# Two attention blocks on one core: the max matmul ahead of the score in even chunks

**Profile.** One profiled execution on the slowest core, in us unless ns is written; L12 is line 12 of the kernel. 1 busy time (PEld: TensorE's weight loads), 2 busy tenths in 40 slices (PEclk: granted clock), 3 DMA queues, 4 the chain that ended last, 5 costly groups with the idle time before them and its releaser, 6 DMA issues.

```text
span 601.3 us, 12767 instructions
## 1 busy us (share of the span) xinstructions
PE 561.1 (93%) x4210; PEld 341.2 (57%) x4210; DVE 448.1 (75%) x774; ACT 346.5 (58%) x664; POOL 459.8 (76%) x226
## 2 busy tenths in 40 slices
PE   3979999999999999899997999899999999999995
PEld 3645544566665565466664566456666556555454
DVE  4387897777778898777786688878777788887534
ACT  2614565765566555856664555675566555666681
POOL 1603888987887878987887687889788887989891
PEclk9998988999999999999998899899999999999999
DMA  7431223123333421233331332312233532233002
GB/s 295 104 82 28 54 54 70 37 72 72 71 71 115 91 61 28 64 89 72 71 72 58 89 72 64 77 47 56 60 72 72 140 72 53 68 103 78 19 19 89
DMA packets 25236, 44.80 MB, mean 75 GB/s; under 512 B 5968, under 2 KB 16208, under 8 KB 25168
## 3 DMA queue, kind: packets, MB, share of 16 engines
q1 hardware_dynamic: 25168, 43.94, 29.2%
HBM read 4.33 MB, written 2.10 MB: 11 GB/s over the span
## 4 chain that ended last, share of the span: by engine, by line
PE 69%; DVE 16%; issue 5%; ACT 3%; POOL 2%; DMA 1%; DVEq 0%; SPq 0%; POOLq 0%; ACTq 0%
PE score_t L849 18%; PE acc L890 17%; PE score_q L866 16%; PE misc L918 10%; DVE max_part L643 8%; PE acc L907 5%; DVE rden L663 4%; POOL psums L492 2%; ACT probs L589 2%; DVE qk L723 1%; DVE xs L685 1%; DMA bs<-in_bias 1%; DVE acc L671 1%; PE score_t L918 1%; ACT ws_hi L566 1%
## 5 line engine op out<-in xcount | busy, mean ns | idle before, releaser
L643 DVE TENSOR_REDUCE max_part<-score_q 128x1 f32<-128x512 f32 x512 | 329.4, 678 | 111.5 <-PE score_q L866 109.2
L589 ACT ACTIVATE probs<-score_t 128x512 f32<-128x512 f32 x496 | 280.4, 597 | 200.5 <-PE score_t L849 185.4
L492 POOL TENSOR_TENSOR psums<-psums,probs 128x1024 f32<-128x1024 f32 x148 | 352.6, 2382 | 15.8 <-ACT probs L589 0.9
L866 PE MATMUL score_q<-k_stack,q_stack 96*128 96x512 f32 x512 | 209.2, 423 | 15.6 <-DVE max_part L643 14.9
L849 PE MATMUL score_t<-q_stack,k_stack 97*128 97x512 f32 x496 | 215.2, 436 | 7.1 <-ACT probs L589 4.2
L492 POOL TENSOR_TENSOR psums<-probs 128x1024 f32<-128x1024 f32 x32 | 76.4, 2387 | 92.7 <-ACT probs L589 92.1
L849 PEld LDWEIGHTS score_t<-q_stack,k_stack 97*128 97x128 f32 x496 | 94.3, 191 | 83.9 <-issue 37.2
L890 PE MATMUL acc<-probs,v_now 128*32 128x256 f32 x2048 | 139.9, 391 | 0.0
L866 PEld LDWEIGHTS score_q<-k_stack,q_stack 96*128 96x128 f32 x512 | 99.0, 194 | 51.6 <-DVE max_part L643 33.8
L890 PEld LDWEIGHTS acc<-probs,v_now 128*32 128x32 f32 x2048 | 54.2, 110 | 65.8 <-issue 38.0
L663 DVE RECIPROCAL rden<-acc 128x128 f32<-128x128 f32 x62 | 58.5, 947 | 11.6 <-PE acc L907 11.6
(11 more groups left out here) (116 smaller groups left out, 394.0 us busy)
## 6 DMA issues: line engine op xcount, KB each, us to landing
q_stack<-qk_hi SPq DMA_DIRECT2D x64, 128.0 KB, 2.3
k_stack<-qk_hi SPq DMA_DIRECT2D x64, 128.0 KB, 2.3
attn<-head_out SPq DMA_DIRECT2D x124, 64.0 KB, 2.0
q_stack<-qk SPq DMA_DIRECT2D x32, 128.0 KB, 2.3
k_stack<-qk SPq DMA_DIRECT2D x32, 128.0 KB, 2.4
v_now<-v_next SPq DMA_DIRECT2D x6, 512.0 KB, 2.9
xs<-in_x SPq DMA_DIRECT2D x4, 512.0 KB, 6.9
probs<-in_w SPq DMA_DIRECT2D x4, 512.0 KB, 7.2
```

What stands on the lines that cost most here:

```text
L492: nc.gpsimd.tensor_tensor(total, probs[:, 0, :] if a == 1 else total, probs[:, a, :], ALU.add).then_inc(sum_done, 1)
L589: nc.scalar.activation(probs[:, c, HALF * u:HALF * u + HALF], score_bank(i, h, c, u)[:, :], ACT.Exp, scale=SCALE).then_inc(exp_done, 1)
L643: nc.vector.tensor_reduce(max_part[:, h % 2, k:k + 1], score_q[(UNITS * h + k) % MAXBANKS][:, :], AX_X, ALU.max, negate=True).then_inc(max ...
L866: nc.tensor.matmul(score_q[g % MAXBANKS][:, :], q_stack[0:PARTS, slot, P * c:P * c + P], k_stack[0:PARTS, slot, HALF * u:HALF * u + HALF], ...
```

**Old kernel.**

| | before |
|---|---|
| median of 3 runs | 600.41 us (599.9 to 602.67) |
| the profiled execution: time / span | 603.07 us / 601.3 us |
| TensorE matmul busy | 561.1 us (93%) |
| TensorE weight load busy | 341.2 us (57%) |
| VectorE busy | 448.1 us (75%) |
| ScalarE busy | 346.5 us (58%) |
| GpSimd busy | 459.8 us (76%) |
| granted TensorE clock, mean | 0.979 |

**Reference program.**

```
x = x + conv_attention(group_norm(x))        # layer 0
x = x + token_attention(group_norm(x))       # layer 1
# both: q, k, v = 1x1 projections of x (256 channels), with biases
#       p = softmax(q k^T / sqrt(32)) over 1024 tokens, per head
#       out = 1x1 projection of (p v), with a bias
```

**Patch.** In the even chunks, `score` stood ahead of the max matmul of its half and now stands behind it, as in the odd chunks. A pair of chunks, S for a score and M for a max matmul, was S M S M, M S M S and is M S M S, M S M S. The work and the waits of each instruction stay the same.

```diff
                     for c in range(CHUNKS):
                         for u in range(HALVES):
 
-                            if c % 2 == 0:
-                                score(i, h, c, u)
                             for ahead, k in max_pieces(first, h, c, u):
                                 if h + ahead < HEADS:
                                     score_for_max(i, h + ahead, k)
                                 elif not last:
                                     score_for_max(i + 1, h + ahead - HEADS, k)
-                            if c % 2 == 1:
-                                score(i, h, c, u)
+                            score(i, h, c, u)
```

**After the run.** Change in run time: -0.41%.

| | before | after |
|---|---|---|
| median of 20 executions each, run side by side | 601.28 us (599.66 to 603.83) | 598.61 us (597.23 to 602.24) |
| ratio, 95% interval | | 0.9959 (0.9945 to 0.9972) |
| profiled execution, time / span | 603.07 / 601.3 us | 602.11 / 600.3 us |
| mean granted TensorE clock in the profiled execution | 0.979 | 0.979 |

The kernel became 0.41% faster, 2.7 us. The profiled execution of the changed kernel is one of its slowest: its 602.11 us lies near the top of its range. This gave the first hint: at the same mean clock, 0.979, the two kernels lie 1.0 us apart, and the first value products start at 57.41 us before and 56.27 us after, so that 1.0 us was there before the heads began. (The mean granted clock is the share of TensorE's full clock, 1.0 at full speed.)

The account below looks back on a forecast made before the run. TensorE, busy 93% of the span, was taken to bound the kernel. A 9 us loss from later exponentials against 5 us back through VectorE gave net 4 us slower: 604 us, range 597 to 611.

Parts of the forecast that it names:

- The rival named beside the forecast: VectorE's head start pays in all 31 waiting heads (10 us), new exponential waits lose 5 us: 595 us; chance of faster 0.20.
- The 0.41 us gap behind the value products: In front of a pair's first score: the gap stays whichever matmul comes first, so the max matmul fills none of it.
- The loss of 0.3 us in 30 pairs, 9 us: In pairs with nothing between their chunks, the odd chunk's first score waits about 0.3 us longer for the even score's exponential.
- The 5 us back through VectorE: VectorE starts a pair's first reduction 0.33 us sooner, shrinking the backlog TensorE's weight loads wait for in some 15 heads.

**Why the prediction was wrong.**

Forecast were 604 us and a loss of 4 us; measured were 598.61 us against 601.28 us, 0.41% faster. The time lay inside the range, the direction was wrong. The rival named beside the forecast, a gain because VectorE's head start pays more than the later exponentials cost, is not what made the kernel faster either: gain and loss of the schedule nearly cancel.

**The main cause of the outcome was not in the forecast: the granted clock.** TensorE was granted 1.2 GHz instead of 2.4 GHz in a few short stretches, and one such stretch cost 1.36 us (the same instructions of the changed kernel took 5.55 us in one execution and 4.19 us in another). In 64 executions of the kernel before, the mean clock (1.0 at full speed) was never above 0.985, with a median time of 601.98 us at 0.979 and 600.10 us at 0.980 to 0.985. The changed kernel had 0.986 to 0.989 in 21 of 28, with a median of 598.38 us. At 0.979 it took 602.05 us, no less than before. The forecast took its sum from a profiled execution as if its clock were fixed, and so put a change of the clock at nothing without a reason.

**The 0.41 us gap behind the value products stays whoever comes first: right.** It stands in front of a max matmul now, at the same length.

**The loss of 0.3 us in 30 pairs, 9 us: right in its mechanism, too large.** Chunks 0 to 5 grew by 3.4 us in all. The number of pairs was about right: 24 of those that can be compared grew, each by 0.08 to 0.24 us, 0.16 us in the mean. The step that failed is the size of the delay: the even score was taken to slip its exponential by 0.33 us. In a pair read in both traces it does slip by 0.32 us (230.04 minus 229.72), but as the second matmul behind the gap it is answered sooner. Its exponential starts 0.58 us behind it (230.62 minus 230.04), against 0.67 us where it came first (231.25 minus 230.58). So the wait grew from 0.34 to 0.57 us only, and in bare heads of the last iteration the pair of chunks 2 and 3 grew from 3.18 to 3.34 us.

**The 5 us back through VectorE: right in its mechanism, 3.0 us in size.** VectorE's first reduction in the pair starts 0.23 us sooner, not 0.33 us (0.52 us behind the pair's first matmul instead of 0.75 us). With chunk 4 alone reordered, the second reciprocal starts 0.81 us behind the value products instead of 1.20 us, and chunk 7's max matmul waits 0.58 us instead of 0.98 us; chunks 6 and 7 gain 4.4 us in all. With chunk 6 alone reordered the kernel took 602.10 us, and chunks 6 and 7 lost 0.6 us. Gain and loss together leave +0.4 us, and -0.1 us in a second trace of the changed kernel: the schedule is worth nothing that can be measured, where a loss of 4 us had been forecast.

**Why the clock falls less often.** That it hangs on the order is shown: with chunk 4 alone reordered the clock was 0.991 in four of six executions and 0.982 and 0.984 in the others, and the kernel took 594.89 us; with chunks 0 and 2 alone it was 0.970 to 0.984, below 0.979 in six of 12 against three of 64 of the kernel before, and the kernel took 604.70 us; with chunk 6 alone 0.976 to 0.985. The order in chunk 4, which shortens TensorE's waits for VectorE, raises the clock; the one in chunks 0 and 2, which lengthens its waits for the exponential, shows no clock above that of the kernel before. By the Trainium skill ("TensorE: Matmul & The Clock Gate", A second HAM failure mode: psum-queue depth-cycling), frequent short idle times between groups of matmuls made the clock of one kernel swing between its two levels. The traces agree in part only. In one trace of the kernel before, the low stretch at 237 us came straight behind two waits of chunk 7 for VectorE, of 1.22 and 0.62 us; with chunk 4 alone reordered these waits were 0.82 and 0.62 us, and the clock stayed at its upper level. But in another trace of the kernel before the same two waits, 1.22 and 0.62 us, stood at the same place and no fall came. In the changed kernel waits of 0.84 and 0.62 us stood ahead of a fall at 380 us in one trace, and of 0.83 and 0.62 us ahead of none in the other. So the two waits alone do not decide it, and that shorter waits are what makes the falls rarer is not shown; what tips the clock in one execution and not in another stays open, as does which stretches are missing in the executions at 0.988, none of which was traced. Reordering chunk 4 in the first iteration only gave a clock of 0.990 and 596.4 to 597.1 us in four of twelve executions, 0.985 in one, and 0.979 or less in seven.

**What to carry to other kernels.**

Look at the mean granted clock of every execution before a difference of half a per cent is explained, and compare times at equal clocks: a profile that falls on another clock than most executions shows a time that most of them do not take. Equal mean clocks do not make all times equal, though: with chunks 0 and 2 alone reordered 3.6 us remained where 1.5 us had been counted in the trace. An order of the work is worth testing by its parts: here chunk 4 alone brought 1%, and with chunks 0, 2 and 6 reordered as well over half of it was gone. And a helper engine's head start pays where its backlog is, not where the order was changed: chunk 4's order shortened a wait in chunk 7.

**What was unexpected of the hardware.**

- The clock of a kernel whose TensorE is 93% busy fell to half for short stretches, not always at the same places: two traces of the kernel before share those near 80 and 97 us, but one has another at 237 us and the other at 382 us. In the changed kernel, executions at 0.979 took 602.05 us and those at 0.986 to 0.989 took 598.38 us. Changing the order of the matmuls in one chunk of eight moved the median clock from 0.979 to 0.991.
- In the pair without projections, the even chunk's first score took 0.48 us in the records when it came first, and its exponential started 0.67 us behind its start; when it came second, 0.40 us and 0.58 us.
- Outside the one stretch where their clocks differ, the intervals between value products repeat within 0.06 us in the two traces of the changed kernel, so that single waits of 0.1 us can be read from two traces.
